# Moving the blend scale of sixteen traces from the multiply on VectorE to a scaled copy on ScalarE

## The chip, the cores and the metric

One core of one Trainium2 chip runs the whole kernel. The metric is the device time of one execution in microseconds (us); lower is better. The core's engines run their own instruction streams and meet only at semaphores: TensorE (PE; its weight loads are shown as PEld), VectorE (DVE), ScalarE (ACT), GpSimd (POOL), and SyncE (SP), which issues the DMAs.

## What is computed

Four layers follow one another on x, 16 sequences of 256 tokens by 256 channels in fp32, each with a residual. The second is an attention pooling, the third a mixture of 8 experts plus a shared one (1024 wide), the fourth an MLP with a part selected per sequence. The change lies in the first:

```python
gated  = x * sigmoid([x, ctx] @ Wg.T + bg)
h1     = gelu(x @ Wn1.T + bn1)
mod    = 0.5 + sigmoid(h1 @ Wn2.T + bn2)           # one value per token and trace, 16 traces
traces[d] = causal_ema(gated * mod[..., d], tau_raws[d])   # h[t] = alpha*h[t-1] + b[t]
temporal  = sum over d of traces[d] * softmax(blend)[d]    # blend: per trace and channel
```

`temporal` then goes through a projection and a sigmoid, multiplies a second branch, and is projected and normalised. The blend weight is constant along the tokens, so it may be applied ahead of the recurrence or behind it.

## The kernel before, in words

Channels lie on the 128 partitions in two halves (`DH` = 2), tokens along the free axis. The 16 sequences are 8 blocks of two; the two sequences of a block are two lanes, s = 0 and 1. The work has two kinds.

**Side pieces.** The first two layers of a lane are cut into 47 pieces, j = 0 to 46; `side(b, s, j)` on each engine does that engine's part of piece j of block b, lane s. Pieces 7 to 22 hold the 16 traces, d = j - 7. For trace d PE spreads row d of `mod` over 128 partitions into the lane's one PSUM bank (L470, "mix"); DVE multiplies `gated` by the blend weight and by that bank in two halves of 128x256 (L864, "mul") and runs the recurrence in two halves (L868, "scan") in a ring of three `trace` buffers; POOL, one piece later, adds the trace into `temporal` (L1031, "add"), trace 0 having been scanned straight into `temporal`. PE's mix d waits for mul d-1, since they share the bank; mul d waits for add d-3, since they share the buffer.

**Expert steps.** 640 steps (`STEPS`), each for one block and one 128-wide piece of a hidden layer. `front(i)`: PE makes gate and up (12 matmuls of 128x512, each product in three passes of high and low parts), ACT the Silu (L716), DVE the product `hid` (L965). `late(i)`: ACT makes `hid_hi` (L725), POOL `hid_lo` (L1036). `back(i)`: PE's down projection (6 matmuls) and, at the end of an expert, DVE's L979 into `acc`. `cut(n)` readies weights: ACT copies a fetched 128x768 piece to `w_hi` (L685), DVE subtracts to get `w_lo` (L941), and SP fetches the piece three further on once `w_lo` is made.

`order()` writes one list of all this by hand, and every engine walks that list, doing its own part of each entry, strictly in order. Block 0's side pieces come first, both lanes alternating, with nothing to run beside them but the set-up and the first nine cuts (interleaved from piece 24 on). After that a step reads: front(i), late(i-1), back(i-3), a cut, then one piece of each lane, as a rate computed from what the next block needs allows. Lane 1 trails lane 0 by 20 pieces, so as a rule only one lane is in its traces.

```python
for h in range(DH):
    last = STT(tr[:, h, :], gated[s][:, h, :], bl[:, h, d:d + 1], ps[:, 0:S], ALU.mult, ALU.mult)
last.then_inc(l_dve[s], 1)
mine(f"mul{d}")
```

Of the kernel before, what the change touches and what calls it, by code (L numbers as in the profile page):

```python
# [5 lines left out]
P = 128  # L6
B, S, D = 16, 256, 256
T = B * S
DH = D // P
# [3 lines left out]
ND = 16  # L13
# [43 lines left out]
def order():  # L57
# [103 lines left out]
    while queue:  # L161
# [5 lines left out]

SIDE_PE = (["h1", "soma", "mod", "gate"] + [f"mix{d}" for d in range(ND)]
           + ["tgate", "proj", "var", "attn", "score", "xT", "probT", "pooled"])
SIDE_ACT = (["x_hi", "ctx_hi", "h1", "soma", "mod", "gate",  # L170
             "t_hi", "tgate", "p_hi", "cen", "sq", "q_hi", "std", "attn", "exp", "xT", "probT"])
SIDE_DVE = (["ctx", "x_lo", "ctx_lo", "mod", "mod_hi", "modpair", "gated"]
            + [f"{what}{d}" for d in range(ND) for what in ("mul", "scan")]
            + ["t_lo", "prod", "p_lo", "q_lo", "rstd", "norm", "affine", "x1", "sc0", "sc1", "score",
# [5 lines left out]
def at(stages, b, name):  # L180

    plain = [x for x in stages if x not in SPLITS]
    if b == 0:
# [4 lines left out]
SETUP_DVE = ["memsets", "alpha1", "alpha", "row_sum", "row_mean", "centred", "lo8", "small", "blmax", "bltop",  # L188
             "blsum", "blend", "lo4", "lo0", "typ", "t0", "t1", "t2", "cnt0", "cnt1", "sg", "ex", "row", "rows",
             "onehot", "bias"]  # L190
# [3 lines left out]
def residual_stack_kernel(nc, xT, chunks, head_chunks, sidew, vec128, w64, vec16, masks, ident, we_rows,  # L194
# [3 lines left out]
    ALU, ACT = mybir.AluOpType, mybir.ActivationFunctionType  # L198
    AX = mybir.AxisListType.X
    ctx = ExitStack()  # L200
    with ctx:
# [19 lines left out]
        gated = [sb(f"gated{s}", [P, DH, S]) for s in range(BB)]  # L221
        temporal = [sb(f"temporal{s}", [P, DH, S]) for s in range(BB)]
        trace = [[sb(f"trace{s}_{i}", [P, DH, S]) for i in range(3)] for s in range(BB)]
        soma = [sb(f"soma{s}", [P, DH, S]) for s in range(BB)]
# [40 lines left out]
        bl = sb("bl", [P, DH, ND])  # L265
# [3 lines left out]
        alpha = sb("alpha", [P, ND + 1])  # L269
# [29 lines left out]
        su_dve, su_act, su_pe = sem("setup_dve"), sem("setup_act"), sem("setup_pe")  # L299
# [19 lines left out]
        def su(stages, name):  # L319
            return stages.index(name) + 1  # L320
# [4 lines left out]
        def act_at(b, name):  # L325
            return at(SIDE_ACT, b, name)

        def dve_at(b, name):
            return at(SIDE_DVE, b, name)
# [6 lines left out]

        def added(d):

            return (l_dve, dve_at, "scan0") if d == 0 else (l_pool, pool_at, f"add{d}")

        x_blk = xT.rearrange("(h p) t -> p h t", p=P)
        y_blk = yT.rearrange("(h p) t -> p h t", p=P)
# [242 lines left out]
        def _(act):  # L585
# [21 lines left out]
            def side(b, s, j):  # L607
                ps, both = ps_side[s], ps_both[s]
                X = x_in[s][b % 2]
                if j == 0 and b:  # L610
                    act.wait_ge(s_x[s][b % 2], x_at(b))
                    act.wait_ge(l_pe[s], pe_at(b - 1, "pooled"))
                    activate(one_hi[s][:], X[:], ACT.Copy).then_inc(l_act[s], 1)
                elif j == 1 and b:
                    act.wait_ge(l_dve[s], dve_at(b, "ctx"))
                    activate(two_hi[s][:], ema[s][:], ACT.Copy).then_inc(l_act[s], 1)
                elif j == 2:
                    if b == 0:
                        act.wait_ge(s_early, 80)
                    act.wait_ge(l_pe[s], pe_at(b, "h1"))  # L620
                    activate(small[s][:], ps[0:A, 0:S], ACT.Gelu, bias=bn1).then_inc(l_act[s], 1)
                elif j == 3:
                    act.wait_ge(l_pe[s], pe_at(b, "soma"))
                    for h in range(DH):
                        last = activate(soma[s][:, h, :], both[:, h, :], ACT.Gelu, bias=bsoma[:, h:h + 1])
                    last.then_inc(l_act[s], 1)
                elif j == 4:
                    if b == 0:
                        act.wait_ge(su_dve, su(SETUP_DVE, "small"))
                    act.wait_ge(l_pe[s], pe_at(b, "mod"))  # L630
                    activate(stat[s][0:ND, :], ps[0:ND, 0:S], ACT.Tanh, bias=bn2_half[:], scale=0.5).then_inc(l_act[s], 1)
                elif j == 5:
                    act.wait_ge(l_pe[s], pe_at(b, "gate"))
                    for h in range(DH):
                        last = activate(gated[s][:, h, :], both[:, h, :], ACT.Tanh, bias=half128[:, h:h + 1], scale=0.5)
                    last.then_inc(l_act[s], 1)
                elif j == 25 and b:
                    act.wait_ge(l_pool[s], pool_at(b, f"add{ND - 1}"))
                    activate(one_hi[s][:], temporal[s][:], ACT.Copy).then_inc(l_act[s], 1)
                elif j == 27:  # L640
                    act.wait_ge(l_pe[s], pe_at(b, "tgate"))
                    if b == 0:
                        act.wait_ge(l_pool[s], pool_at(b, f"add{ND - 1}"))
                    for h in range(DH):
                        last = activate(trace[s][0][:, h, :], both[:, h, :], ACT.Tanh,
                                        bias=half128[:, 2 + h:3 + h], scale=0.5)
                    last.then_inc(l_act[s], 1)
                elif j == 29 and b:
                    act.wait_ge(l_dve[s], dve_at(b, "prod"))
                    activate(two_hi[s][:], trace[s][0][:], ACT.Copy).then_inc(l_act[s], 1)  # L650
                elif j == 31:
                    act.wait_ge(l_pe[s], pe_at(b, "proj"))
                    activate(ema[s][:], both, ACT.Copy, scale=0.5).then_inc(l_act[s], 1)
                    act.wait_ge(l_act[s], act_at(b, "cen"))
                    activate(gated[s][:], ema[s][:], ACT.Square).then_inc(l_act[s], 1)
                    if b:
                        act.wait_ge(l_act[s], act_at(b, "sq"))
                        activate(one_hi[s][:], gated[s][:], ACT.Copy).then_inc(l_act[s], 1)
                elif j == 33:
                    act.wait_ge(l_pe[s], pe_at(b, "var"))  # L660
                    activate(stat[s][:], ps[:, 0:S], ACT.Sqrt, bias=eps[:]).then_inc(l_act[s], 1)
                elif j == 38:
                    act.wait_ge(l_pe[s], pe_at(b, "attn"))
                    activate(small[s][:], ps[0:A, 0:S], ACT.Tanh, bias=ba1).then_inc(l_act[s], 1)
                elif j == 41:
                    act.wait_ge(l_dve[s], dve_at(b, "top"))
                    score, prob = trace[s][0:2]
                    for jh in range(2):
                        last = activate(prob[:, jh, :], score[:, jh, :], ACT.Exp, bias=top[s][:, jh:jh + 1],
                                        accum_out=den[s][:, jh:jh + 1])  # L670
                    last.then_inc(l_act[s], 1)
                    act.wait_ge(l_pe[s], pe_at(b, "xT"))
                    activate((gated if b == 0 else one_hi)[s][:], both, ACT.Copy).then_inc(l_act[s], 1)
                elif j == 44:
                    act.wait_ge(l_pe[s], pe_at(b, "probT"))
                    activate((soma if b == 0 else two_hi)[s][:], both, ACT.Copy).then_inc(l_act[s], 1)
# [67 lines left out]
        def _(dve):  # L744
            V, TS, TT, STT = nc.vector, nc.vector.tensor_scalar, nc.vector.tensor_tensor, nc.vector.scalar_tensor_tensor

            def done(name):
                dve.wait_ge(su_dve, su(SETUP_DVE, name))
# [71 lines left out]
            def side(b, s, j):  # L820
# [32 lines left out]
                elif 7 <= j < 7 + ND:  # L853
                    d = j - 7
                    tr = trace[s][d % 3]
                    if d == 0:
                        mine("gated")
                    if d == 0 and b == 0:
                        done("blend")
                    if d > 3:  # L860
                        dve.wait_ge(l_pool[s], pool_at(b, f"add{d - 3}"))
                    dve.wait_ge(l_pe[s], pe_at(b, f"mix{d}"))
                    for h in range(DH):
                        last = STT(tr[:, h, :], gated[s][:, h, :], bl[:, h, d:d + 1], ps[:, 0:S], ALU.mult, ALU.mult)  # L864
                    last.then_inc(l_dve[s], 1)
                    mine(f"mul{d}")
                    for h in range(DH):
                        last = V.tensor_tensor_scan((temporal[s] if d == 0 else tr)[:, h, :],  # L868
                                                    alpha[:, d:d + 1].broadcast_to([P, S]),
                                                    tr[:, h, :], 0.0, ALU.mult, ALU.add)  # L870
                    last.then_inc(l_dve[s], 1)
                elif j == 26 and b:
# [140 lines left out]
        def _(pool):  # L1013
# [9 lines left out]
                        in_offset=bass.IndirectOffsetOnAxis(ap=ex_row[:, q:q + 1], axis=0)).then_inc(s_we[i], 16)  # L1023

            def side(b, s, j):
                if 9 <= j < 8 + ND:
                    d = j - 8
                    pool.wait_ge(l_dve[s], dve_at(b, f"scan{d}"))
                    if d > 1:
                        pool.wait_ge(l_pool[s], pool_at(b, f"add{d - 1}"))  # L1030
                    nc.gpsimd.tensor_tensor(temporal[s][:], temporal[s][:], trace[s][d % 3][:],  # L1031
                                            ALU.add).then_inc(l_pool[s], 1)
# [88 lines left out]
```

## Time and profile before

| | |
|---|---|
| time, median of 3 runs | 3092.2 us (3090.62 to 3092.5) |
| the profiled execution | 3092.2 us, span from first to last instruction 3090.4 us |
| PE / PEld / DVE / ACT / POOL busy | 2925.1 / 2339.0 / 1947.2 / 1459.8 / 1198.3 us |
| mean granted TensorE clock | 0.975 |

Busy times are unions of an engine's instructions; a busy engine is not an engine at its peak, and an instruction that is held up after it has started counts as busy all the while. So PE's share says how often it had something in hand, and a long mean duration on DVE or POOL may hold time in which the instruction stood still.

### The profile page before, as it was taken

Reading aid. Unit: us, or ns where it says so; the run is one execution under the profiler, and the core shown is the slowest. Engines: PE = TensorE matmul, PEld = TensorE weight load, DVE = VectorE, ACT = ScalarE, POOL = GpSimd, SP = SyncE. Lnnn points to the kernel's source line nnn. Section 1 sums busy time; section 2 is a strip of 40 time slices with the busy share of each in tenths; the row PEclk is TensorE's granted clock in tenths of the full one; section 3 lists DMA queues with packets and bytes.
Section 4 is the critical chain, followed back from the end, with each engine's and each line's share of the span. In section 5 each row is a group of like instructions: output and inputs, shape, how many; then the busy total and the mean of one; then the engine's idle time right before and its main releaser. Section 6 shows DMA issues by size and latency. Waiting matters only on the chain.

```text
span 3090.4 us, 36502 instructions
## 1 busy us (share of the span) xinstructions
PE 2925.1 (95%) x13102; PEld 2339.0 (76%) x13102; DVE 1947.2 (63%) x2951; ACT 1459.8 (47%) x2442; POOL 1198.3 (39%) x900
## 2 busy tenths in 40 slices
PE   3499998999899999999999999999999999999998
PEld 2277776877677678777878778787787888888887
DVE  8767968787775766657665585746677443333343
ACT  1255454655545554453554455444464445333454
POOL 2234434443443443424353353433444333333333
PEclk7699999999999999999999999999999999999999
DMA  1122222322211221111121121111131112111131
GB/s 57 62 63 81 72 80 71 93 78 80 75 37 39 67 88 41 45 41 45 42 78 45 42 76 59 46 47 36 43 91 53 42 45 80 57 57 47 50 115 42
DMA packets 75941, 185.95 MB, mean 60 GB/s; under 512 B 9320, under 2 KB 22000, under 8 KB 75760
## 3 DMA queue, kind: packets, MB, share of 16 engines
q1 hardware_dynamic: 74480, 179.41, 19.4%
q0 software_dynamic: 1280, 4.20, 0.4%
q8 instruction: 105, 1.72, 0.2%
q14 instruction: 76, 0.62, 0.1%
HBM read 179.38 MB, written 4.19 MB: 59 GB/s over the span
## 4 chain that ended last, share of the span: by engine, by line
PE 77%; DVE 14%; issue 5%; ACT 2%; POOL 1%; DMA 0%; DVEq 0%; ACTq 0%; POOLq 0%; SPq 0%
PE bank L412 17%; PE bank L413 16%; PE bank L414 16%; PE ps_out L412 8%; PE ps_out L414 8%; PE ps_out L413 8%; DVE w_lo L941 3%; DVE trace L868 3%; DVE trace L864 2%; PE bank L470 1%; PE bank L405 1%; POOL temporal L1031 1%; DVE acc L979 1%; DVE hid L965 1%; ACT w_hi L685 1%
## 5 line engine op out<-in xcount | busy, mean ns | idle before, releaser
L1036 POOL TENSOR_TENSOR hid_lo<-hid,hid_hi 128x512 fp32r<-128x512 f32 x640 | 857.4, 1340 | 1668.5 <-ACT hid_hi L725 1668.2
L412 PE MATMUL bank<-res_lo,w_hi 128*128 128x512 f32 x2432 | 982.1, 404 | 8.6 <-issue 3.9
L413 PE MATMUL bank<-res_hi,w_lo 128*128 128x512 f32 x2432 | 954.4, 392 | 0.0
L414 PE MATMUL bank<-res_hi,w_hi 128*128 128x512 f32 x2432 | 953.8, 392 | 0.0
L965 DVE TENSOR_TENSOR hid<-hid,bank 128x512 f32<-128x512 f32 x576 | 391.2, 679 | 624.8 <-PE bank L414 534.3
L941 DVE TENSOR_TENSOR w_lo<-w_raw,w_hi 128x768 fp32r<-128x768 f32 (+2 forms) x520 | 525.3, 1011 | 369.2 <-ACT w_hi L685 315.1
L716 ACT ACTIVATE hid<-bank 128x512 f32<-128x512 f32 x576 | 344.1, 597 | 722.7 <-PE bank L414 721.2
L412 PEld LDWEIGHTS bank<-res_lo,w_hi 128*128 128x128 f32 x2432 | 460.6, 189 | 128.9 <-issue 20.6
L685 ACT ACTIVATE w_hi<-w_raw 128x768 fp32r<-128x768 f32 x392 | 330.8, 845 | 477.8 <-PE ps_out L414 471.7
L414 PEld LDWEIGHTS bank<-res_hi,w_hi 128*128 128x128 f32 x2432 | 460.1, 189 | 101.4
L412 PE MATMUL ps_out<-hid_lo,w_hi 128*128 128x512 f32 (+1 forms) x1344 | 512.5, 381 | 22.6 <-DVE acc L979 22.1
L413 PEld LDWEIGHTS bank<-res_hi,w_lo 128*128 128x128 f32 x2432 | 461.5, 190 | 84.4
L414 PE MATMUL ps_out<-hid_hi,w_hi 128*128 128x512 f32 (+1 forms) x1344 | 511.1, 380 | 0.0
L413 PE MATMUL ps_out<-hid_hi,w_lo 128*128 128x512 f32 (+1 forms) x1344 | 510.8, 380 | 0.0
L725 ACT ACTIVATE hid_hi<-hid 128x512 fp32r<-128x512 f32 x640 | 399.1, 624 | 40.7 <-DVE hid L965 39.9
L1031 POOL TENSOR_TENSOR temporal<-temporal,trace 128x512 f32<-128x512 f32 x240 | 328.4, 1368 | 203.1 <-DVE trace L868 203.1
L868 DVE TENSOR_TENSOR_SCAN trace<-alpha,trace 128x256 f32<-128x256 f32 x480 | 385.0, 842 | 8.2
L412 PEld LDWEIGHTS ps_out<-hid_lo,w_hi 128*128 128x128 f32 x1344 | 253.1, 188 | 82.2 <-issue 29.5
L413 PEld LDWEIGHTS ps_out<-hid_hi,w_lo 128*128 128x128 f32 x1344 | 253.3, 188 | 49.1
L414 PEld LDWEIGHTS ps_out<-hid_hi,w_hi 128*128 128x128 f32 x1344 | 253.3, 188 | 47.9
L864 DVE SCALAR_TENSOR_TENSOR trace<-gated,bl,bank 128x256 f32<-128x256 f32 x512 | 219.9, 469 | 38.1 <-PE bank L470 37.8
L470 PE MATMUL bank<-mod_pair,sel 48*128 48x256 f32 x256 | 104.1, 407 | 79.3 <-DVE trace L864 78.4
(164 smaller groups left out, 1762.9 us busy)
## 6 DMA issues: line engine op xcount, KB each, us to landing
w_raw<-in_chunks SPq DMA_DIRECT2D x392, 384.0 KB
w_raw<-in_head_chunks SPq DMA_DIRECT2D x64, 224.0 KB
x_in<-in_xT SPq DMA_DIRECT2D x16, 256.0 KB, 3.4
out_yT<-acc SPq DMA_DIRECT2D x8, 512.0 KB, 3.0
acc<-in_sidew SPq DMA_DIRECT2D x2, 512.0 KB, 5.6
acc<-in_masks SPq DMA_DIRECT2D x1, 512.0 KB
acc<-in_sidew SPq DMA_DIRECT2D x1, 320.0 KB, 4.5
we_in<-in_we_rows,ex_row POOLq DMA_INDIRECT x16, 5.3
```

The costliest lines, as they stand in the source:

```text
L412: mm(out, wh, xl, start=start and i == 0, stop=False, skip_group_check=not lone)
L413: mm(out, wl, xh, start=False, stop=False, skip_group_check=not lone)
L414: last = mm(out, wh, xh, start=False, stop=end, skip_group_check=not lone)
L685: last = activate(w_hi[k][:], raw[:], ACT.Copy)
L716: activate(h[:], ps_gate[i % 2][:], ACT.Silu).then_inc(s_act, 1)
L725: activate(hid_hi[i % DEPTH][:], hid[i % 3][:], ACT.Copy).then_inc(s_hhi, 1)
L864: last = STT(tr[:, h, :], gated[s][:, h, :], bl[:, h, d:d + 1], ps[:, 0:S], ALU.mult, ALU.mult)
L868: last = V.tensor_tensor_scan((temporal[s] if d == 0 else tr)[:, h, :], alpha[:, d:d + 1].broadcast_to([P, S]), tr[:, h, :], 0.0, ALU.mult ...
L941: return TT(w_lo[k][:, cols], src, f(w_hi[k][:, cols]), ALU.subtract)
L965: TT(h[:], h[:], ps_up[i % 2][:], ALU.mult).then_inc(s_hid, 1)
L1031: nc.gpsimd.tensor_tensor(temporal[s][:], temporal[s][:], trace[s][d % 3][:], ALU.add).then_inc(l_pool[s], 1)
L1036: nc.gpsimd.tensor_tensor(hid_lo[i % DEPTH][:], hid[i % 3][:], f(hid_hi[i % DEPTH][:]), ALU.subtract).then_inc(s_hlo, 1)
```

## The change

The multiply by the blend weight leaves DVE's mul. Mul becomes one tensor_tensor of 128x512, `gated` times the PSUM bank, the bank read twice by a broadcast over the two halves. Scan 0 now also stays in its `trace` buffer. ACT gets a new stage "w" for every trace: once scan d is done, two ACTIVATE Copy instructions of 128x256 with the blend weight as a per-partition scale, in place (for trace 0, into `temporal`). It stands in ACT's part of piece 8+d. POOL's add d waits for w d in place of scan d and moves from piece 8+d to piece 9+d. Mul 3 now waits for w 0; mul d > 3 waits for add d-3 as before. The wait of block 0 on the blend weights moves from DVE to ACT.

```diff
-SIDE_ACT = (["x_hi", "ctx_hi", "h1", "soma", "mod", "gate",
-             "t_hi", "tgate", "p_hi", "cen", "sq", "q_hi", "std", "attn", "exp", "xT", "probT"])
+SIDE_ACT = (["x_hi", "ctx_hi", "h1", "soma", "mod", "gate"] + [f"w{d}" for d in range(ND)]
+            + ["t_hi", "tgate", "p_hi", "cen", "sq", "q_hi", "std", "attn", "exp", "xT", "probT"])
...
-            return (l_dve, dve_at, "scan0") if d == 0 else (l_pool, pool_at, f"add{d}")
+            return (l_act, act_at, "w0") if d == 0 else (l_pool, pool_at, f"add{d}")
...
+                elif 8 <= j < 8 + ND:
+                    d = j - 8
+                    if d == 0 and b == 0:
+                        act.wait_ge(su_dve, su(SETUP_DVE, "blend"))
+                    act.wait_ge(l_dve[s], dve_at(b, f"scan{d}"))
+                    tr = trace[s][d % 3]
+                    dst = temporal[s] if d == 0 else tr
+                    for h in range(DH):
+                        last = activate(dst[:, h, :], tr[:, h, :], ACT.Copy, scale=bl[:, h, d:d + 1])
+                    last.then_inc(l_act[s], 1)
...
-                    if d == 0 and b == 0:
-                        done("blend")
-                    if d > 3:
+                    if d == 3:
+                        dve.wait_ge(l_act[s], act_at(b, "w0"))
+                    elif d > 3:
                         dve.wait_ge(l_pool[s], pool_at(b, f"add{d - 3}"))
                     dve.wait_ge(l_pe[s], pe_at(b, f"mix{d}"))
-                    for h in range(DH):
-                        last = STT(tr[:, h, :], gated[s][:, h, :], bl[:, h, d:d + 1], ps[:, 0:S], ALU.mult, ALU.mult)
-                    last.then_inc(l_dve[s], 1)
+                    TT(tr[:], gated[s][:], ps[:, 0:S].unsqueeze(1).broadcast_to([P, DH, S]), ALU.mult).then_inc(l_dve[s], 1)
                     mine(f"mul{d}")
                     for h in range(DH):
-                        last = V.tensor_tensor_scan((temporal[s] if d == 0 else tr)[:, h, :],
-                                                    alpha[:, d:d + 1].broadcast_to([P, S]),
+                        last = V.tensor_tensor_scan(tr[:, h, :], alpha[:, d:d + 1].broadcast_to([P, S]),
                                                     tr[:, h, :], 0.0, ALU.mult, ALU.add)
...
-                if 9 <= j < 8 + ND:
-                    d = j - 8
-                    pool.wait_ge(l_dve[s], dve_at(b, f"scan{d}"))
+                if 10 <= j < 9 + ND:
+                    d = j - 9
+                    pool.wait_ge(l_act[s], act_at(b, f"w{d}"))
                     if d > 1:
                         pool.wait_ge(l_pool[s], pool_at(b, f"add{d - 1}"))
```

## Rows read from the trace of the kernel before

**Rows 1.** Busy time by stretch: PE, PEld, DVE, ACT, POOL, granted clock, DMA share, GB/s.
```profile
160.00:1200.00 1040.00, 991.24 (x4444) 782.42 (x4444) 781.20 (x1134) 535.91 (x862) 430.53 (x316) 0.98 0.23 69
1200.00:3090.00 1890.00, 1868.35 (x8470) 1513.99 (x8468) 1044.39 (x1582) 890.37 (x1522) 724.52 (x546) 1.00 0.19 55
```

**Rows 2.** PE's waits, first to 160 us, then 160 to 1200 us.
```profile
PE bank L470 <- DVE trace L864: 54.6, 30, 2.0
...
PE bank L470 <- DVE trace L864: 23.8, 24, 2.4
```

**Rows 3.** Timeline of DVE and POOL, block 0's traces, 36 to 43 us.
```profile
36.17 1.27 DVE L868 TENSOR_TENSOR_SCAN trace<-alpha,trace 128x256 f32<-128x256 f32 x2
...
38.24 1.68 DVE L868 TENSOR_TENSOR_SCAN trace<-alpha,trace 128x256 f32<-128x256 f32 x2
...
39.84 0.84 DVE L864 SCALAR_TENSOR_TENSOR trace<-gated,bl,bank 128x256 f32<-128x256 f32 x2
40.00 1.26 POOL L1031 TENSOR_TENSOR temporal<-temporal,trace 128x512 f32<-128x512 f32 x1 [1.21 <-DVE trace L868]
40.72 1.67 DVE L868 TENSOR_TENSOR_SCAN trace<-alpha,trace 128x256 f32<-128x256 f32 x2
```

**Rows 4.** Scans of block 0 one by one: minimum/median/maximum ns, 50 to 105 us.
```profile
L868 DVE TENSOR_TENSOR_SCAN trace<-alpha,trace x44: 657/875/1095, 50.6 to 103.6; 128x256 f32<-128x256 f32 x44
```

**Rows 5.** Timeline at 320 us: POOL's instruction begins during a pair of scans.
```profile
320.62 2.33 DVE L868 TENSOR_TENSOR_SCAN trace<-alpha,trace 128x256 f32<-128x256 f32 x2
320.81 1.59 POOL L1036 TENSOR_TENSOR hid_lo<-hid,hid_hi 128x512 fp32r<-128x512 f32 x1 [1.81 <-ACT hid_hi L725]
```

**Rows 6.** Groups kept apart by shape: busy us, mean ns, idle before.
```profile
L965 DVE TENSOR_TENSOR hid<-hid,bank 128x512 f32<-128x512 f32 x576 | 391.2, 679 | 624.8 <-PE bank L414 534.3 <-ACT hid L716 90.4
L725 ACT ACTIVATE hid_hi<-hid 128x512 fp32r<-128x512 f32 x640 | 399.1, 624 | 40.7 <-DVE hid L965 39.9 <-PE ps_out L414 0.2
L685 ACT ACTIVATE w_hi<-w_raw 128x768 fp32r<-128x768 f32 x392 | 330.8, 845 | 477.8 <-PE ps_out L414 471.7 <-DMA w_raw<-in_chunks 4.8 <-issue 0.2
```

**Rows 7.** Timeline of ACT and DVE around the end of block 0's traces.
```profile
30.38 2.30 ACT L685 ACTIVATE w_hi<-w_raw 128x768 fp32r<-128x768 f32 x3
...
109.10 3.73 DVE L941 TENSOR_TENSOR w_lo<-w_raw,w_hi 128x768 fp32r<-128x768 f32 x3
...
111.60 0.84 ACT L645 ACTIVATE trace<-bank,half 128x256 f32<-128x256 f32 x2 [78.92 <-PE bank L405]
...
115.81 1.28 DVE L877 SCALAR_TENSOR_TENSOR trace<-trace,soma 128x512 f32<-128x512 f32 x2
```

**Rows 8.** Timeline of one step with a trace and a cut, 219 to 224 us.
```profile
219.76 0.65 DVE L965 TENSOR_TENSOR hid<-hid,bank 128x512 f32<-128x512 f32 x1
219.92 1.29 POOL L1031 TENSOR_TENSOR temporal<-temporal,trace 128x512 f32<-128x512 f32 x1 [1.21 <-DVE trace L868]
220.34 1.68 DVE L941 TENSOR_TENSOR w_lo<-w_raw,w_hi 128x768 fp32r<-128x768 f32 x1
221.95 0.86 DVE L864 SCALAR_TENSOR_TENSOR trace<-gated,bl,bank 128x256 f32<-128x256 f32 x2
222.03 1.29 POOL L1036 TENSOR_TENSOR hid_lo<-hid,hid_hi 128x512 fp32r<-128x512 f32 x1 [0.82 <-ACT hid_hi L725]
222.84 1.61 DVE L868 TENSOR_TENSOR_SCAN trace<-alpha,trace 128x256 f32<-128x256 f32 x2
223.45 0.38 PE L470 MATMUL bank<-mod_pair,sel 48*128 48x256 f32 x1
224.38 0.66 DVE L965 TENSOR_TENSOR hid<-hid,bank 128x512 f32<-128x512 f32 x1
```

**Rows 9.** Line L864 by stretch: length, DVE busy (instructions), clock, DMA.
```profile
160.00:400.00 240.00, 27.47 (x64) 0.98 0.25 76
400.00:1200.00 800.00, 71.42 (x167) 0.98 0.23 67
1200.00:2400.00 1200.00, 94.02 (x218) 1.00 0.18 53
```

## The prediction

> **What bounds the kernel now.** I read the busy times by stretch first. Two regimes matter. From 160 us on PE has work in hand nearly always: 991 of 1040 us up to 1200 us, 1868 of 1890 us behind that [rows 1]. DVE is busy for 781 of the first 1040 us, so what it does there is not free. Before 160 us block 0's side pieces run with no expert step to cover them; PE's waits there are almost all for the mul, 30 times, 54.6 us [rows 2]. So time can be won or lost in block 0's traces, where DVE and what stands with it set the pace, and between 160 and 1200 us, where PE waited 23.8 us for a mul [rows 2].
>
> Then the timeline of block 0's traces, which is the heart of the case. DVE never idles there. Read the starts of the scans: the one at 38.24 comes 2.07 us behind the one at 36.17; from then on the distance is 2.48 us (38.24 to 40.72) with the same instructions. What is new at 38.24 is POOL's add. A pair of scans lasts 1.27 us when POOL is still, 1.68 us when an add is under way as it is issued [rows 3]. Singly, scans of that stretch last from 657 to 1095 ns [rows 4]: the first of a pair stands still until the add ends. The mul beside the same add keeps its 0.84 us [rows 3, 8]. So scans (two SBUF operands) and POOL's adds exclude each other, and the mul, one operand of which is in PSUM, does not take part. The other direction shows at 320 us: POOL's instruction begins inside the first scan, takes 1.59 instead of 1.26 to 1.29 us, and the pair takes 2.33 us, that is 1.06 us more than 1.27 [rows 5]. The waiting POOL instruction was let in between the two scans.
>
> The excluding parts of one iteration are the add, 1.26 us, and two scans, some 0.61 us each from start to start: 2.48 us, all of the iteration. The mul costs nothing in block 0: it lies under the add, and the add can start there because it is released the moment the scan ends.
>
> The Trainium skill (SBUF — State Buffer, "SBUF: two separate sides") says that VectorE with two SBUF inputs and GpSimd share a port pair as an exclusive lock for a whole instruction. By this rule the trace agrees (1095 against 657 ns); by a shared bandwidth the add too would have stretched, and it stays at 1.26.
>
> **The change, part by part.** *DVE's mul.* Two instructions, 0.84 to 0.86 us, with some 0.88 us from their start to the scan's (221.95 to 222.84) [rows 8], become one 128x512 with the same kinds of operands as L965, which takes 679 ns on average [rows 6]. I take 0.68 plus 0.04 to the scan, 0.72 us: 0.16 less. The repeated reading of the bank is nowhere in this form; bounds are 0.65 (the shortest L965 shown [rows 8]) and 0.86, what the pair took. Times 256 muls that is 41 us of DVE time (0 to 59), but by the above not 41 us of the span.
>
> *ACT's w.* 512 instructions of 128x256 from SBUF. L685 and L725 give 845 and 624 ns for 768 and 512 elements [rows 6], so 221 ns per 256, and 403 ns for 256. The pair L645, 128x256 out of PSUM, lasts 0.84 us [rows 7]. For a pair I take 0.84, bounds 0.71 (two of 403 overlapped by 0.1) and 0.86. ACT gains 256 x 0.84 = 215 us of work on 536 busy of 1040 and 890 of 1890 us [rows 1]: it does not become the bound. The Trainium skill (ScalarE: Activation LUTs, "Rules for kernel authors") budgets about 0.3 us per ACTIVATE and 0.83 ns per element, by which a pair would be an estimated 1.02 us; the sum does not use it.
>
> *POOL's add is released later.* From a scan's end the add now waits for a semaphore, the pair w, and another: 0.08 + 0.84 + 0.08, about 1.0 us (0.87 to 1.02), where it was 0.08. This is the dear part.
>
> Block 0. Count from the start of a second scan. It ends at 0.66, w ends at 1.59, the add asks at 1.67. DVE starts the next mul at 0.58, ends it at 1.26, and issues the first scan at 1.30, which holds the port until about 1.81. The add asks inside that time, gets in at 1.81, as at 320 us, and runs to 3.07; the second scan, issued at 1.91, stands until then. Its like start is at about 2.96, against 2.48 before. So 0.48 us more, because the mul no longer lies under the add: 1.26 + 1.22 + 0.48 uncovered. From the first add's lane on there are 29 iterations (lane 1 of trace 1 to lane 1 of trace 15): +14.0 us. Three iterations ahead of any add win 0.16 each: -0.5.
>
> The end of block 0's traces. Before, ACT had run the first three L685 at 30.38, since nothing stood ahead of them in its list; DVE took the three L941 at 109.10, straight behind the last scan, 3.73 us [rows 7]. Now 32 pairs w stand ahead of these L685, so the first w_lo is there some 2 us later behind the last scan (0.92 for w, 0.85 for the first L685), and with it SP's next fetch, cut 3 that waits for that fetch, and L877 that follows cut 3 in DVE's list (115.81). The three L685 also stand ahead of L645 (111.60). I charge 2.0 us, bounds 0.5 (if the fetch was in time anyway) and 2.5. Block 0 in all: 14.0 - 0.5 + 2.0 = +15.5 us.
>
> 160 to 1200 us. A step with a trace and a cut, 219.76 to 224.38, takes 4.62 us and DVE is busy in all of it [rows 8]. The excluding parts are the add, 1.29, L1036, 1.29, L941, 0.96 when nothing holds it, and two scans, 1.27: 4.8 us in records that overlap a little, so the port is full. It fits because the product L965 (0.65) lies under the add and the mul (0.86) under L1036; L941 stands 0.7 us, the scan 0.3 us. Now the add asks 1.0 us behind the scan, when L965 is over and L941 has the port: L965 is uncovered, 0.58 us from its start to L941's. With the mul under the add, both POOL instructions and two scans behind it, I get 4.95 (if L1036 gets in ahead of the add) to 5.15 us: 0.45 us over the step. PE does not feel it at once: mix at 223.45 comes 0.64 us behind the end of the mul at 222.81, and the mul moves some 0.85 us earlier against the scan before it, since L941 is no longer held. That is 1.5 us of slack, three traces' worth. Line L864 has 231 instructions up to 1200 us [rows 9], so 115 muls in seven runs of 16: less 3.3 each, 92 that could cost 0.45, 41 us in full. But steps without a trace stand between, and DVE idles 259 of 1040 us [rows 1], in which a lag is made good; yet PE's waits for L864 show that in places there was no slack at all. I take half, +20 us, bounds 0 and +45.
>
> Behind 1200 us, 109 muls in 1200 us [rows 9] lie far apart and DVE idles 45% [rows 1]: 0, bound +10. ACT's own queue: w d is behind the next cut's L685, when scan d is done; behind it stand Silu, `hid_hi` and the next w_hi. Silu starts at most 0.3 us later, and PE needs `hid` two steps on: 0 in the sum.
>
> Sum: 3090.4 + 15.5 + 20 = 3126 us of span; the profiled run's time is 1.8 us above its span and equals the median, so 3128 us.
>
> **The rivals.** *Only block 0 pays.* In the expert steps the lag is made good in steps without a trace. For it: DVE's idle quarter; against it: the step of rows 8 has none. 3092 + 15.5 = 3108.
>
> *The lag goes over in full,* 41 us up to 1200 and 10 behind, and PE's clock falls in the gaps (0.98 granted to 1200 us, 1.00 behind [rows 1]): 3092 + 15.5 + 51 + some 10 = 3169.
>
> *Faster.* The mechanism: a pair of scans is not parted, since the add asks only after the second scan is issued (1.91 on the count above), which needs a w of over 1.08 us, 0.24 more than taken. Then the add runs under the next mul as before and block 0 stays at 2.48 us an iteration, 0 in place of 14. With L941 not held and 0.16 us less per mul PE regains half of its 23.8 us: 3092 - 12 = 3080. Against it: no ACT row near this form is that long, and one late add holds the next one back into a first scan. The Trainium skill (Perfetto Trace Analysis, "Optimizing Scalar/DVE Operations") would offload to ScalarE when DVE is saturated, and block 0 looks that way; by that it would be this case.
>
> *Nothing measurable.* The uncovered parts in block 0 are made up by DVE's 41 us later on: 3092.
>
> **How the numbers follow.** Likeliest, both stretches pay: 0.45, 3128, own range 3115 to 3150. Only block 0: 0.27, 3108. In full: 0.14, 3169. Faster: 0.08. Nothing: 0.06. Within 0.2% is 3086 to 3098, about what a measurement of this kernel can tell from no change. Slower: 0.45 + 0.27 + 0.14 = 0.86; same 0.06; faster 0.08. The range leaves out the faster cases and the upper half of the full one: 3098 to 3168.
>
> **What would show it.** In block 0: starts of scan pairs some 2.96 us apart in place of 2.48; the second scan of a pair long (about 1.7 us), not the first; the add at 1.59 instead of 1.26; the last scan near 123 us in place of 109. From 160 to 1200 us: more PE waits for the mul, L941 nearer to 0.95 us, scans longer. Mul near 0.68 us, w pairs near 0.84. I am wrong if the adds find the port free (scans stay at 0.66), if w is so long that it changes the phase, or if DVE's lag never reaches PE.

## The result: 54 us slower, and the profile after

| | before | after |
|---|---|---|
| median of the runs | 3091.41 us (4 runs, 3089.02 to 3092.5) | 3145.81 us (4 runs, 3137.66 to 3146.37) |
| ratio | | 1.0171, 95% interval 1.0153 to 1.0188 |
| the profiled execution | 3092.2 us | 3139.24 us |
| span | 3090.4 us | 3137.3 us |

The forecast was 3128 us in a range of 3098 to 3168. The changed kernel's executions fall into two groups, two at 3137.7 and 3139.2 us with a mean granted clock of 0.973 and 0.972, three at 3145.7 to 3146.4 us with 0.968 or 0.969. The profiled one is of the first group. What follows is counted in it, so it accounts for 47 of the 54 us; of the slower three there is no trace, and what takes their 7 us stays open.

Busy time by stretch first, after (columns as in [rows 1]):

```profile
160.00:1200.00 1040.00, 959.41 (x4270) 754.31 (x4270) 779.26 (x991) 610.65 (x1062) 431.70 (x305) 0.98 0.23 69
1200.00:3137.00 1937.00, 1914.04 (x8676) 1550.61 (x8674) 1050.23 (x1502) 991.82 (x1773) 746.16 (x557) 1.00 0.18 54
```

PE has lost 32 us of the middle stretch (991 to 959); DVE is as busy as before in it, with less work done. The granted clock is 0.98 and 1.00, as before. Where the time went is best seen from the first instruction of the expert steps on; each of the 640 steps has one Silu on ACT, or in 64 of them a Gelu in its place. ACT's first Silu begins at 170.80 us, where it began at 158.67 us: 12.1 us are lost in block 0. From the first Silu to the activation of step 240 it is 1232.7 us against 1200.5, to that of the last step 2956.0 against 2921.1: 32 us lost in the first 240 steps, 3 in the other 400.

**Block 0.** Timeline after of DVE, ACT and POOL, to be held against [rows 3]:

```profile
37.96 0.91 ACT L645 ACTIVATE trace<-trace,bl 128x256 f32<-128x256 f32 x2 [0.92 <-DVE trace L876]
38.54 2.29 DVE L876 TENSOR_TENSOR_SCAN trace<-alpha,trace 128x256 f32<-128x256 f32 x2
38.95 1.34 POOL L1038 TENSOR_TENSOR temporal<-temporal,trace 128x512 f32<-128x512 f32 x1 [38.50 <-ACT trace L645]
40.75 0.66 DVE L873 TENSOR_TENSOR trace<-gated,bank 128x512 f32<-128x512 f32 x1
40.87 0.91 ACT L645 ACTIVATE trace<-trace,bl 128x256 f32<-128x256 f32 x2 [2.00 <-DVE trace L876]
41.44 2.29 DVE L876 TENSOR_TENSOR_SCAN trace<-alpha,trace 128x256 f32<-128x256 f32 x2
41.85 1.34 POOL L1038 TENSOR_TENSOR temporal<-temporal,trace 128x512 f32<-128x512 f32 x1 [1.56 <-ACT trace L645]
```

Read an iteration from 38.54 to 41.44: 2.90 us, against 2.48. The pair of scans is 2.29 us long and holds the whole add in its middle, while the mul at 40.75 has nothing beside it but ACT. One by one, the scans of block 0 and PE's waits before 160 us (columns as in [rows 4] and [rows 2]):

```profile
L876 DVE TENSOR_TENSOR_SCAN trace<-alpha,trace x48: 691/1188/1686, 50.3 to 117.8; 128x256 f32<-128x256 f32 x48
```

```profile
PE bank L470 <- DVE trace L873: 65.2, 30, 2.5
```

The second scan of a pair now stands 1.0 us, where the first stood 0.4. The end of block 0's traces, timeline after, against [rows 7]:

```profile
122.39 0.91 ACT L645 ACTIVATE trace<-trace,bl 128x256 f32<-128x256 f32 x2 [2.00 <-DVE trace L876]
123.21 2.29 ACT L695 ACTIVATE w_hi<-w_raw 128x768 fp32r<-128x768 f32 x3
...
124.07 3.13 DVE L948 TENSOR_TENSOR w_lo<-w_raw,w_hi 128x768 fp32r<-128x768 f32 x3 [1.71 <-ACT w_hi L695]
...
130.31 1.29 DVE L884 SCALAR_TENSOR_TENSOR trace<-trace,soma 128x512 f32<-128x512 f32 x2
```

**A traced step with a cut.** Timeline after, to be held against [rows 8]:

```profile
240.22 0.66 DVE L972 TENSOR_TENSOR hid<-hid,bank 128x512 f32<-128x512 f32 x1
240.33 0.91 ACT L645 ACTIVATE trace<-trace,bl 128x256 f32<-128x256 f32 x2 [2.85 <-DVE trace L876]
240.80 0.95 DVE L948 TENSOR_TENSOR w_lo<-w_raw,w_hi 128x768 fp32r<-128x768 f32 x1
241.15 0.58 ACT L726 ACTIVATE hid<-bank 128x512 f32<-128x512 f32 x1
241.62 0.62 ACT L735 ACTIVATE hid_hi<-hid 128x512 fp32r<-128x512 f32 x1
241.67 0.68 DVE L873 TENSOR_TENSOR trace<-gated,bank 128x512 f32<-128x512 f32 x1
242.32 1.28 POOL L1043 TENSOR_TENSOR hid_lo<-hid,hid_hi 128x512 fp32r<-128x512 f32 x1 [2.57 <-ACT hid_hi L735]
242.38 3.40 DVE L876 TENSOR_TENSOR_SCAN trace<-alpha,trace 128x256 f32<-128x256 f32 x2
243.56 1.68 POOL L1038 TENSOR_TENSOR temporal<-temporal,trace 128x512 f32<-128x512 f32 x1
245.70 0.66 DVE L972 TENSOR_TENSOR hid<-hid,bank 128x512 f32<-128x512 f32 x1
```

The step takes 5.48 us against 4.62 in [rows 8]. DVE's L948 is not held any more (0.95 for 1.68), but both of POOL's instructions now fall on the two scans, 3.40 us for 1.61. The chain to read is ACT's: it stands 2.85 us for the scan, and w, Silu and `hid_hi` follow one upon another; `hid_lo` can only begin at 242.32, just ahead of the scan at 242.38, and the add, which now stands behind `hid_lo` in POOL's list, parts the scans. PE's mix then waits for the next mul. ACT's and PE's waits after, 160 to 1200 us:

```profile
ACT trace L645 <- DVE trace L876: 114.9, 56, 4.4
```

```profile
PE bank L470 <- DVE trace L873: 32.9, 29, 3.7
PE ps_out L412 <- DVE acc L986: 20.8, 11, 4.7
```

### The profile page after: what moved, and what is told of

The parts are those of the page before. It is cut to its first block, busy times and chain, and to the rows that moved or that the text cites. A ratio compares the mean times of both kernels' runs of the same rounds, so it can differ in the third digit from the quotient of the medians.

```text
span 3137.3 us, 36776 instructions
## 1 busy us (share of the span) xinstructions
PE 2929.3 (93%) x13102; PEld 2339.7 (75%) x13102; DVE 1960.2 (62%) x2695; ACT 1661.5 (53%) x2954; POOL 1223.9 (39%) x900
## 4 chain that ended last, share of the span: by engine, by line
PE 72%; DVE 16%; issue 6%; ACT 4%; POOL 0%; DMA 0%; DVEq 0%; ACTq 0%; SPq 0%; POOLq 0%
PE bank L412 16%; PE bank L413 15%; PE bank L414 15%; PE ps_out L412 8%; PE ps_out L414 7%; PE ps_out L413 7%; DVE trace L876 5%; DVE w_lo L948 3%; DVE trace L873 2%; DVE hid L972 1%; PE bank L470 1%; PE bank L405 1%; DVE acc L986 1%; ACT w_hi L695 1%; ACT L726 1%
## 5 line engine op out<-in xcount | busy, mean ns | idle before, releaser
L948 DVE TENSOR_TENSOR w_lo<-w_raw,w_hi 128x768 fp32r<-128x768 f32 (+2 forms) x520 | 487.8, 938 | 377.7 <-ACT w_hi L695 319.9
L876 DVE TENSOR_TENSOR_SCAN trace<-alpha,trace 128x256 f32<-128x256 f32 x512 | 499.2, 1015 | 8.8
L1038 POOL TENSOR_TENSOR temporal<-temporal,trace 128x512 f32<-128x512 f32 x240 | 363.4, 1514 | 83.9 <-ACT trace L645 83.9
L645 ACT ACTIVATE trace<-trace,bl 128x256 f32<-128x256 f32 x480 | 216.4, 499 | 193.1 <-DVE trace L876 193.1
```

What stands on the lines that cost most here:

```text
L645: last = activate(dst[:, h, :], tr[:, h, :], ACT.Copy, scale=bl[:, h, d:d + 1])
L876: last = V.tensor_tensor_scan(tr[:, h, :], alpha[:, d:d + 1].broadcast_to([P, S]), tr[:, h, :], 0.0, ALU.mult, ALU.add)
L948: return TT(w_lo[k][:, cols], src, f(w_hi[k][:, cols]), ALU.subtract)
```

## The experiments

Medians beside the kernel before measured on the same chip; ratios with 95% intervals. "Steps" is the time from the first Silu to ACT's activation of the last step, in the profiled execution (before 2921.1 us, after 2956.0).

**The merged mul alone.** The blend weight is left out.

```diff
-                    for h in range(DH):
-                        last = STT(tr[:, h, :], gated[s][:, h, :], bl[:, h, d:d + 1], ps[:, 0:S], ALU.mult, ALU.mult)
-                    last.then_inc(l_dve[s], 1)
+                    TT(tr[:], gated[s][:], ps[:, 0:S].unsqueeze(1).broadcast_to([P, DH, S]), ALU.mult).then_inc(l_dve[s], 1)
```

> The merged mul alone: one 128x512 multiply by the bank, no blend weight anywhere (it is left out), scan 0 straight into temporal and the add released by the scan as before. Port theory (adds and scans exclude each other; in block 0 the mul lies under the add): an iteration of block 0 stays at 2.48 us, block 0 ends within 1 us of before, and the total is 3075 to 3092 us, any gain coming from the expert steps. Rival (DVE's own work sets the pace): an iteration falls by the 0.16 to 0.2 us of the mul to about 2.3 us, block 0 ends 5 us earlier, total 3060 to 3075 us.

Measured: 3083.71 us against 3091.67, ratio 0.9978 (0.9969 to 0.9987); first Silu at 158.08, steps 2913.8. DVE in block 0 of this kernel:

```profile
62.70 1.86 DVE L866 TENSOR_TENSOR_SCAN trace<-alpha,trace 128x256 f32<-128x256 f32 x2
64.49 0.66 DVE L863 TENSOR_TENSOR trace<-gated,bank 128x512 f32<-128x512 f32 x1
65.18 1.86 DVE L866 TENSOR_TENSOR_SCAN trace<-alpha,trace 128x256 f32<-128x256 f32 x2
```

The iteration is 2.48 us to the hundredth, with a mul 0.18 us shorter: the pair of scans has grown from 1.68 to 1.86 by just that. So the mul was free in block 0, and the whole merge is worth 8 us, nearly all in the expert steps. A traced step with a cut does not gain either: 4.60 us (L963 at 233.93 and at 238.53) against 4.62.

**All of the change but the merged mul.** Nothing is left out; the weight is back in the mul, and ACT's two copies have a constant scale of 1.

```diff
-                    TT(tr[:], gated[s][:], ps[:, 0:S].unsqueeze(1).broadcast_to([P, DH, S]), ALU.mult).then_inc(l_dve[s], 1)
+                    for h in range(DH):
+                        last = STT(tr[:, h, :], gated[s][:, h, :], bl[:, h, d:d + 1], ps[:, 0:S], ALU.mult, ALU.mult)
+                    last.then_inc(l_dve[s], 1)
...
-                        last = activate(dst[:, h, :], tr[:, h, :], ACT.Copy, scale=bl[:, h, d:d + 1])
+                        last = activate(dst[:, h, :], tr[:, h, :], ACT.Copy, scale=1.0)
```

> The mul as before in two halves with the blend weight, and all of the rest of the change: ACT's two copies (scale 1.0) behind each scan, the add waiting for them one piece later. Theory (the late release of the add and what waits on ACT is the whole loss): slower than the changed kernel, since the uncovered mul is now 0.16 us longer: an iteration of block 0 about 3.07 us against 2.91, a traced step with a cut about 5.6 us against 5.49, total 3155 to 3175 us. Rival (the merged mul with its doubly read bank costs something): clearly faster than the changed kernel, under 3135 us.

Measured: 3156.53 us, ratio 1.0211 (1.0197 to 1.0224). DVE in block 0:

```profile
63.05 2.29 DVE L878 TENSOR_TENSOR_SCAN trace<-alpha,trace 128x256 f32<-128x256 f32 x2
65.26 0.84 DVE L874 SCALAR_TENSOR_TENSOR trace<-gated,bl,bank 128x256 f32<-128x256 f32 x2
66.14 2.29 DVE L878 TENSOR_TENSOR_SCAN trace<-alpha,trace 128x256 f32<-128x256 f32 x2
```

An iteration takes 3.09 us, as expected (3.07), and 0.18 more than after the change: the mul is longer by just that, and now it counts in full. A traced step with a cut takes 5.30 us (hid at 236.62 and at 241.92), not 5.6: there the size was missed, though the total is slower than the changed kernel as forecast. The run differs in one more thing than meant: with the constant scale ACT's pair takes 0.72 us in place of 0.91, so ACT's list behind the scan is shorter too; what that is worth was not isolated. The merged mul is not at fault.

**The change by block.** In block 0 only, then in blocks 1 to 7 only; a helper chooses the old or the new form of mul, w and add.

```diff
+        def scaled(b):
+            return b == 0        # in the second kernel: b > 0
...
-                elif 8 <= j < 8 + ND:
+                elif 8 <= j < 8 + ND and scaled(b):
...
-                if 10 <= j < 9 + ND:
-                    d = j - 9
-                    pool.wait_ge(l_act[s], act_at(b, f"w{d}"))
+                if 10 - (not scaled(b)) <= j < 9 - (not scaled(b)) + ND:
+                    d = j - 9 + (not scaled(b))
+                    if scaled(b):
+                        pool.wait_ge(l_act[s], act_at(b, f"w{d}"))
+                    else:
+                        pool.wait_ge(l_dve[s], dve_at(b, f"scan{d}"))
```

> The change in block 0 alone, the other seven blocks as before. Theory (two losses that add up): the first Silu of the expert steps 12 us later, then no further difference: 3101 to 3106 us. Rival (the lost time in the expert steps is a consequence of how block 0 ends, e.g. of the weights or fetches being late): nearly all of the 54 us, over 3130 us.

> The change in blocks 1 to 7 alone, block 0 as before. Theory: first Silu as before at 158.7 us, then 35 to 42 us lost, nearly all before step 240: 3126 to 3135 us. Rival (see the run with block 0 alone): within 5 us of before.

Measured: block 0 only 3104.57 us, ratio 1.0041 (1.0027 to 1.0054), first Silu at 171.60, steps 2920.6. The rest only 3129.55 us, ratio 1.0129 (1.0114 to 1.0145), first Silu at 158.71, steps 2956.4. Two losses, 13 and 38 us, 51 together of the 54. The steps of the second kernel take what they take with the whole change (2956.0), so their loss does not come from how block 0 ends.

**w cut to 8 columns.** The weight is left out of the other columns of traces 1 to 15.

```diff
-                        last = activate(dst[:, h, :], tr[:, h, :], ACT.Copy, scale=bl[:, h, d:d + 1])
+                        n = S if d == 0 else 8
+                        last = activate(dst[:, h, 0:n], tr[:, h, 0:n], ACT.Copy, scale=bl[:, h, d:d + 1])
```

> The changed kernel with w cut to 8 of 256 columns for traces 1 to 15 (their blend weight is left out but for these columns); every wait and place stays. A pair w falls from 0.91 to about 0.4 us. Port theory for block 0: the add now asks about 1.2 us after the second scan's start, just ahead of the first scan (1.30), and an iteration is the asking time plus 1.74 us, 2.9 us, so shortening w by half a microsecond wins nothing in block 0 (29 iterations within 2 us of the changed kernel in all). Rival (w's duration adds to a chain): an iteration falls by 0.5 to 2.4 us, block 0 ends 14 us earlier. Expert steps: what waits on ACT behind the scan (w, Silu, hid_hi) is 0.5 us shorter, so a traced step with a cut takes about 5.0 us against 5.49; total 3115 to 3135 us.

Measured: 3139.44 us, ratio 1.0147 (1.013 to 1.0164); first Silu at 174.31, steps 2952.8. Timeline of block 0:

```profile
60.88 0.66 DVE L874 TENSOR_TENSOR trace<-gated,bank 128x512 f32<-128x512 f32 x1
60.99 0.49 ACT L646 ACTIVATE trace<-trace,bl 128x8 f32<-128x8 f32 x2 [2.50 <-DVE trace L877]
61.56 1.26 POOL L1039 TENSOR_TENSOR temporal<-temporal,trace 128x512 f32<-128x512 f32 x1 [1.73 <-ACT trace L646]
61.57 2.38 DVE L877 TENSOR_TENSOR_SCAN trace<-alpha,trace 128x256 f32<-128x256 f32 x2
63.88 0.65 DVE L874 TENSOR_TENSOR trace<-gated,bank 128x512 f32<-128x512 f32 x1
```

With w down from 0.91 to 0.49 us the iteration is 2.99 us (61.57 to 64.56), even 0.09 longer: the add is 0.01 us ahead of the first scan and holds up both. This is the sharpest mark against a chain of latencies. The total, forecast at 3115 to 3135 us, was missed. In the steps only 3 of 35 us come back, and those not steadily (5.3 us up to step 40, 1.3 up to step 160). A traced step with a cut does take 5.08 us (scans at 235.47 and at 240.55); why the others did not follow stays open. The 3 us may be too few: they set an execution at this kernel's median against one of the changed kernel that is 7 us below its median.

**w and add one piece later.** Nothing is left out.

```diff
-                elif 8 <= j < 8 + ND:
-                    d = j - 8
+                elif 9 <= j < 9 + ND:
+                    d = j - 9
...
-                if 10 <= j < 9 + ND:
-                    d = j - 9
+                if 11 <= j < 10 + ND:
+                    d = j - 10
```

> The changed kernel with w and add one piece later in the lists of ACT and POOL (w d in piece 9+d, add d in piece 10+d). In block 0 the order on ACT and POOL stays the same, so it is the same 12 us there. In the expert steps ACT meets w a whole step after the scan and never stands still for it. If it is ACT's standing still that delays Silu, hid_hi and with them hid_lo onto the scans, a traced step falls from 5.49 to 5.2 us or less and the total to 3110 to 3135 us. Rival (the late adds alone do it, and with only three trace buffers mul d now waits for an add of its own step): as slow as the changed kernel or slower, 3140 us or more.

Measured: 3126.72 us, ratio 1.0117 (1.01 to 1.0134); block 0's iteration as after (2.91 us), the first Silu at 173.41, 2.6 us later than after, for a cause that stays open; steps 2940.8. A traced step with a cut:

```profile
236.47 0.66 DVE L972 TENSOR_TENSOR hid<-hid,bank 128x512 f32<-128x512 f32 x1
237.05 0.94 DVE L948 TENSOR_TENSOR w_lo<-w_raw,w_hi 128x768 fp32r<-128x768 f32 x1
...
238.63 2.73 DVE L876 TENSOR_TENSOR_SCAN trace<-alpha,trace 128x256 f32<-128x256 f32 x2
241.28 0.66 DVE L972 TENSOR_TENSOR hid<-hid,bank 128x512 f32<-128x512 f32 x1
```

ACT's wait for the scan is gone from its list of waits, and the step takes 4.81 us. I put the 15 us that come back of the steps' 35 down to ACT's standing still; the edit also moves the add once more, so they are what moving both is worth. 20 remain.

**Only the add one piece later,** on top of the merged mul alone (no w, the weight left out).

```diff
-                if 9 <= j < 8 + ND:
-                    d = j - 8
+                if 10 <= j < 9 + ND:
+                    d = j - 9
```

> The merged mul alone with no w and no blend weight at all, and POOL's add one piece later (9+d), released by the scan. Block 0 as with the merged mul alone (2.48 us an iteration), since POOL's order does not change there. In the expert steps hid_lo now stands ahead of the add. If the place of the add in POOL's list matters by itself, 5 to 20 us over the merged mul alone (3084); if only its release and what ACT holds up matter, within 4 us of it.

Measured: 3107.77 us, ratio 1.0053 (1.0036 to 1.007); block 0 at 2.48 us an iteration, steps 2934.0, 20.2 us over the merged mul alone and all of it by step 240. In total it is 23 us more than the merged mul alone, each against the kernel before on its own chip, above the 5 to 20 expected: the place matters, and more than I thought. A traced step of this kernel, DVE and POOL:

```profile
237.90 0.94 DVE L939 TENSOR_TENSOR w_lo<-w_raw,w_hi 128x768 fp32r<-128x768 f32 x1
...
238.72 1.29 POOL L1034 TENSOR_TENSOR hid_lo<-hid,hid_hi 128x512 fp32r<-128x512 f32 x1 [1.88 <-ACT hid_hi L725]
...
239.48 2.72 DVE L866 TENSOR_TENSOR_SCAN trace<-alpha,trace 128x256 f32<-128x256 f32 x2
239.97 1.67 POOL L1029 TENSOR_TENSOR temporal<-temporal,trace 128x512 f32<-128x512 f32 x1
```

The scan before is over when POOL still waits for `hid_hi`; the add's input is ready, but it stands behind `hid_lo` in the list and so lands on the next scan instead of lying under L963. Its place alone costs this, with no w at all.

**ACT's load alone,** on top of the merged mul alone (the weight left out): w's two copies at w's place, on data that nobody waits for.

```diff
+                elif 8 <= j < 8 + ND:
+                    d = j - 8
+                    if d:
+                        act.wait_ge(l_act[s], act_at(b, f"w{d - 1}"))
+                    for h in range(DH):
+                        last = activate(ema[s][:, h, :], X[:, h, :], ACT.Copy, scale=half128[:, h:h + 1])
+                    last.then_inc(l_act[s], 1)
```

> The merged mul alone plus w's work on ACT at w's place (piece 8+d, two 128x256 copies with a per-partition scale), but on data that nobody waits for (x into a buffer that is free at that time), each pair waiting only for the pair before it; no blend weight in the result. It holds ACT's load without its wait for the scan and without a later add. Theory (the standing still and the late adds cost, not ACT's 215 us): within 4 us of the merged mul alone, 3080 to 3088 us. Rival (ACT's load delays Silu and hid_hi): over 3095 us.

Measured: 3095.3 us, ratio 1.0007 (0.9998 to 1.0016), steps 2923.8. The theory missed here: 11.6 us over the merged mul alone, 10.0 of them in the steps. The rival's bound is just met. The load is not free, with ACT busy 625 of 1040 us in the middle stretch. It does not show in a traced step with a cut, which takes 4.61 us here (L970 at 230.91 and at 235.52); of the 10.0 us 3.6 are lost up to step 240 and 6.4 behind it. Which instructions wait there I did not isolate.

**Three ways to keep the add at once behind the scan and still merge the mul.** Nothing is left out in any. In the first ACT scales the spread row inside the PSUM bank ahead of mul:

```diff
+                    act.wait_ge(l_pe[s], pe_at(b, f"mix{d}"))
+                    activate(both[:, 1, :], ps[:, 0:S], ACT.Copy, scale=bl[:, 1, d:d + 1])
+                    activate(both[:, 0, :], ps[:, 0:S], ACT.Copy, scale=bl[:, 0, d:d + 1]).then_inc(l_act[s], 1)
...
+                    TT(tr[:], gated[s][:], both, ALU.mult).then_inc(l_dve[s], 1)
```

> The blend weight on ACT ahead of the mul: ACT scales the spread row from the first half of the PSUM bank into both halves, mul is one 128x512 of gated times the whole bank, scan and add as before the change (the add asks as the scan ends). Port theory: the add keeps its place under the mul, block 0 stays at 2.48 us an iteration, and the total is that of the merged mul alone, 3080 to 3090 us, if ACT's two copies fit between mix and mul (per lane 4.95 us, chain 0.66 + 0.6 + 0.9 + waits). Rival (215 us more of ACT work and one more hand-over cost what they cost wherever they stand): 3120 us or more.

In the second ACT writes gated times the weight into the free trace buffer ahead of mul, in piece 7+d; in the third the same in piece 6+d:

```diff
+                    elif d > 3:
+                        act.wait_ge(l_pool[s], pool_at(b, f"add{d - 3}"))
+                    for h in range(DH):
+                        last = activate(trace[s][d % 3][:, h, :], gated[s][:, h, :], ACT.Copy, scale=bl[:, h, d:d + 1])
...
+                    TT(tr[:], tr[:], ps[:, 0:S].unsqueeze(1).broadcast_to([P, DH, S]), ALU.mult).then_inc(l_dve[s], 1)
```

> The blend weight on ACT again, but off every chain: ahead of mul d, in piece 7+d, ACT writes gated times the weight into the free trace buffer (it waits only for add d-3), and mul d is one 128x512 in place, that buffer times the bank; scan and add as before the change. Nothing is left out. Theory: 3080 to 3088 us, as the merged mul alone, and so faster than before the change: ACT never waits for work in hand, the add asks as the scan ends. Rival (ACT's load itself costs, or the in-place mul): 3092 us or more.

> As the run before (scale_gated), with ACT's pair one piece earlier (6+d), so that mul d never finds it unfinished. If in the run before mul waited for ACT somewhere, a few us faster than it; if not, within 2 us, or slower by what ACT waits for gated and for add d-3, up to 10 us.

Measured: 3098.15 us, ratio 1.0019 (1.0009 to 1.0028); 3097.47 us, 1.0018 (1.0009 to 1.0027); 3109.11 us, 1.0056 (1.0042 to 1.007). In all three the first Silu is at 157.9 to 158.3 us, so block 0 loses nothing, which bears out the port: the same ACT work on the other side of the mul is free there. But the totals forecast for the first two, 3080 to 3090 and 3080 to 3088 us, were missed, and none of the three beats the kernel before: the merge brings 8 us, and with ACT's copies 14 us are lost again in the first two, 25 in the third. In the steps the first two lose 13.8 and 11.6 us over the merged mul alone; the load alone lost 10.0. The third is 12 us worse than the second by one piece, beyond the 10 I had allowed; of the 13.5 us between their steps 10.5 lie behind step 240. The cause stays open.

## Why the prediction came out as it did

*What bounds block 0.* Right, and the experiments show it: adds and scans exclude each other, and a mul under the add is free. The merged mul alone and the 8-column w are the proof from two sides. One reading was too strong: PE's waits before 160 us are not "almost all for the mul"; it is 54.6 us of 94, and nearly all of the rest lies outside block 0's traces.

*Mul, w.* Mul 0.675 us on average against 0.68 forecast; a pair w 0.91 against 0.84, still inside the stretch in which the add parts the scans. In this trace ACT's two copies out of SBUF were slower than I had worked out from L685 and L725, though below the 1.02 us estimated from the Trainium skill (ScalarE: Activation LUTs, "Rules for kernel authors").

*Block 0, +14.0.* Forecast 2.96 us an iteration, measured 2.91. By the end of the last scan, 109.2 against 122.4 us, it is 13.2, against 13.5 with the first iterations' gain. The sign of an add of 1.59 us did not follow from the count, which has it asking at 1.67 and ending at 3.07, that is 1.40 us; measured is 1.34.

*The end of block 0, +2.0.* Missed: -1.1. The first w_lo came 1.8 us later behind the last scan, about as worked out, and L884 8.0 us behind it against 6.6; but ACT's further cuts, which had waited up to 2.4 us for their fetches (118.17, 121.40), now came 1.9 us apart, and by the first Silu the delay had turned into a gain. I had taken one fetch and not followed the next ones. This is read from the two traces; no run isolates it.

*160 to 1200 us, +20.* The size was off: 32 us by step 240, 35 in all. The direction, the shift from L941 to the scans and the uncovered L965 were as forecast. The step that failed is the one on ACT's queue: "Silu starts at most 0.3 us later, and PE needs `hid` two steps on: 0 in the sum". ACT stood 115 us for the scan in that stretch, and Silu, `hid_hi` and POOL's `hid_lo` behind it came late together; a traced step took 5.48 us, not 4.95 to 5.15. I asked when PE needs `hid` and not what else `hid_lo` meets when it is late: the scans. Moving w out of that wait, and the add with it, brings 15 us back. A second term stood nowhere in the sum: the add moved one piece, past `hid_lo` in POOL's list, 20 us by itself. And ACT's 215 us of work, charged at nothing, cost 10. With the merge's own gain of 7 these make 38 of the steps' 35 us. By place they fit as well: 37 for the 32 measured up to step 240, 1 for the 3 behind it. The three were each measured in another kernel, so that they come near the sum does not show that they are separate. Half of 41 us was right in order, from an account that was too simple, and that the total fell inside the range is in part luck: the part that was missing fitted into a bound set for something else, the lag of DVE.

*Behind 1200 us, 0.* Measured +3 in the last 400 steps, and not because nothing happens there: the merge alone gains 2 in them, ACT's load alone costs 6.

*The rivals.* Faster needed an add that keeps off the pair of scans; in block 0 it asked about 0.4 us into the first scan and parted them (the last section has where the line runs). Only block 0 would have been 3108; the run with block 0 alone gives 3104.6, but the rest alone costs 38 us over the kernel before. The lag in full, 3169, is above all that was measured for this change, and the lower clock that it counted on does not show in the two stretches of the profiled execution (0.98 and 1.00 before and after). Nothing measurable is ruled out by the interval.

## What to carry to other kernels

Where DVE instructions with two SBUF operands and GpSimd's alternate, draw the two on one line as if they were one engine, and ask which instruction with a PSUM operand lies under GpSimd's. An edit that takes work from DVE there can gain nothing, and one that delays GpSimd's start past the covered instruction uncovers most of it (0.43 us of a mul of 0.66 here, 0.61 of one of 0.84). When a wait is put into an in-order queue, price what is late behind it by what it will newly collide with, not only by when the bounding engine needs it; and price the move of an instruction past another in a third engine's list as an edit of its own.

## What was not expected of the hardware

Halving ACT's w (0.91 to 0.49 us) made an iteration longer (2.90 to 2.99 us): GpSimd's instruction 0.01 us ahead of the first scan holds the pair longer than one that gets in between the two scans, since then the first scan at least runs while GpSimd waits. There is a line, though, behind which GpSimd is too late. A second scan starts 0.61 us behind an unhindered first. In the thirteen traces of this case a GpSimd instruction began 453 times inside such a first scan (0.69 us long). All 418 times that it began up to 0.565 us into it, it was let in between the two; all 35 times that it began from 0.574 us on, the second scan ran first and GpSimd stood. One of the late ones, in the trace after:

```profile
356.58 1.27 DVE L876 TENSOR_TENSOR_SCAN trace<-alpha,trace 128x256 f32<-128x256 f32 x2
357.25 1.71 POOL L1043 TENSOR_TENSOR hid_lo<-hid,hid_hi 128x512 fp32r<-128x512 f32 x1 [4.61 <-ACT hid_hi L735]
```

So the mechanism of the rival that forecast a faster kernel exists; in the trace after it was met 3 times of 54.
